# A two-layer graph network: node rows expanded by one float32 product in place of three bfloat16 ones, and smaller VectorE steps in pass two

### Which function is being tuned?

```python
# layer 0: attention over edges, 8 heads of 32
q, k, v = feat @ Wq.T + bq, feat @ Wk.T + bk, feat @ Wv.T + bv
score = clip(einsum('ehd,ehd->eh', q[dst], k[src]) / sqrt(32), -10, 10)
alpha = exp(score) / segment_sum(exp(score), dst)[dst]
x = feat + segment_sum(alpha * v[src], dst) @ Wp.T + bp
x = x + gelu(layernorm(x) @ W1.T + b1) @ W2.T + b2
# layer 1: additive attention, normalised over the source
z = leaky_relu(proj_s[src] + proj_t[dst], 0.2)
e = z @ W_attn.T
alpha = exp(e) / segment_sum(exp(e), src)[src]
out = segment_sum(feature[src] * alpha, dst) @ W_fc.T + b_fc
```

### Which lines change?

- Node rows are stored in DRAM as float32 (`part_rows`), without the split into three bfloat16 parts, and stored in double-buffered form; the loops over the five batches are unrolled on two engines. The one-hots that ScalarE makes for the expansion are float32, and one float32 product expands a tile in both passes.
- The clip of pass one is a SCALAR_TENSOR_TENSOR with a tile of -CLIP in place of a TENSOR_SCALAR with two constants.
- In pass two the low one-hot is built in four pieces and the spread of the exponentials in three, placed between the pairs; the two narrow columns of a pair are added straight from PSUM and the gathered rows into `low_dots`, in place of a copy; from the third visit on the attention vector is read from a PSUM bank.
- Buffers move: the rooms of pass one's gathers, the small tables and the statistics lie elsewhere.

The diff, cut to its core:

```diff
+LOWS = 4
...
-        part_rows = dram("part_rows", [NP, 3, CW], BF16)
+        part_rows = dram("part_rows", [NP, CW])
...
-        target = wide[:, NB:2 * NB, 0:CW]
-        parts = sb("parts", [P, W, 3, CW], BF16)
-        visit_parts = parts[:, NB:NB + 2]
+        room = sb("room", [P, ROOM])
+        visit_rows = room[:, G * P:G * P + 2 * CW].rearrange("p (o c) -> p o c", o=2)
...
-        parts_f = parts[:].rearrange("p w a c -> p (w a c)").bitcast(F32)
-        kv_at = (NB + 2) * 3 * CW // 2 + 11
-        kv_rooms = [ring_flat[:, 0:6 * 4 * C], slots[:, 0:3 * 4 * C], parts_f[:, kv_at:kv_at + 6 * 4 * C]]
-        kv_pairs = [room[:, i * 4 * C:(i + 1) * 4 * C].rearrange("p (j c) -> p j c", j=2) for room, n in zip(kv_rooms, (6, 3, 6)) for i in range(n)]
+        kv_at = G * P + 2 * CW + 12
+        kv_rooms = [ring_flat[:, 0:6 * 4 * C], slots[:, 0:3 * 4 * C], room[:, kv_at:kv_at + 4 * 4 * C], xwm_flat[:, 0:2 * 4 * C]]
+        kv_pairs = [room[:, i * 4 * C:(i + 1) * 4 * C].rearrange("p (j c) -> p j c", j=2) for room, n in zip(kv_rooms, (6, 3, 4, 2)) for i in range(n)]
         assert len(kv_pairs) == PAIRS
-        hots_t = [xwm_flat[:, 0:G * P // 2].bitcast(BF16).rearrange("p (j n) -> p j n", j=G),
-                  parts_f[:, kv_at:kv_at + G * P // 2].bitcast(BF16).rearrange("p (j n) -> p j n", j=G)]
+        hots_t = room[:, 0:G * P].rearrange("p (j n) -> p j n", j=G)
...
+        attn_bank = pa[:, C:2 * C]
...
+
+        def q_rows(it):
+            return wide[:, it % 2 * NB:(it % 2 + 1) * NB, 0:C]
+
+        def target_rows(it):
+            return wide[:, it % 2 * NB:(it % 2 + 1) * NB, 0:CW]
+
...
+        den_at = kv_at + G * P // 2
         lo_hot = spare_b[:, 2 * den_at:2 * den_at + G * P].rearrange("p (n j) -> p n j", j=G)
-        low_iota = spare_b[:, 0:G * P].rearrange("p (n j) -> p n j", j=G)
+        low_iota = spare_b[:, 2 * kv_at:2 * kv_at + G * P].rearrange("p (n j) -> p n j", j=G)
         hi_at = 2 * den_at + G * P
-        hi_hot = spare_b[:, hi_at:hi_at + G * W].rearrange("p (n j) -> p n j", j=G)
-        iota_j = spare_b[:, hi_at + G * W:hi_at + 2 * G * W].rearrange("p (n j) -> p n j", j=G)
-        hi_ex = spare_b[:, hi_at + 2 * G * W:hi_at + 5 * G * W].rearrange("p (a n j) -> p a n j", a=3, j=G)
-        ex_parts = spare_b[:, hi_at + 5 * G * W:hi_at + 5 * G * W + 3 * G].rearrange("p (a j) -> p a j", a=3)
-        ex_at = -(-(hi_at + 5 * G * W + 3 * G) // 32) * 16
+        narrow_end = R * CW + 4
+        hi_hot, iota_j = [xwm_flat[:, narrow_end + i * G * W // 2:narrow_end + (i + 1) * G * W // 2].bitcast(BF16).rearrange("p (n j) -> p n j", j=G)
+                          for i in (0, 1)]
+        hi_ex = spare_b[:, hi_at:hi_at + 3 * G * W].rearrange("p (a n j) -> p a n j", a=3, j=G)
+        ex_parts = spare_b[:, hi_at + 3 * G * W:hi_at + 3 * G * W + 3 * G].rearrange("p (a j) -> p a j", a=3)
+        ex_at = -(-(hi_at + 3 * G * W + 3 * G) // 32) * 16
         ex_v, kept, left0, left1, left2 = [spare[:, ex_at + i * G:ex_at + (i + 1) * G] for i in range(5)]
...
                 def node_parts(node, parity):
-                    sp.dma_start(visit_parts[:, bass.ds(parity, 1), :, 0:width].rearrange("p o a c -> p (o a) c"),
-                                 part_rows[bass.ds(node, P), :, 0:width]).then_inc(node_in[L], 16)
+                    sp.dma_start(visit_rows[:, bass.ds(parity, 1), 0:width].rearrange("p o c -> p (o c)"),
+                                 part_rows[bass.ds(node, P), 0:width]).then_inc(node_in[L], 16)
 
...
             def store_parts(it):
-                sp.wait_ge(split_v, (W // NB + it) * SPLITS + SPLITS + 1)
-                sp.sem_inc(sp_seen, 1)
-                sp.dma_start(part_rows[bass.ds(it * (NB * P), NB * P), :, :].rearrange("(s p) a c -> p s (a c)", p=P),
-                             parts[:, 0:NB].rearrange("p s a c -> p s (a c)")).then_inc(part_out, 16)
+                sp.dma_start(part_rows[it * NB * P:(it + 1) * NB * P, :].rearrange("(s p) c -> p s c", p=P),
+                             target_rows(it)).then_inc(part_out, 16)
...
-                    for a in range(3):
-                        mm = pe.matmul(into, hots_t[L][:, 2 * p + i, :], flat(visit_parts[:, bass.ds(parity, 1), a, 0:width]),
-                                       start=(a == 0), stop=(a == 2))
+                    mm = pe.matmul(into, hots_t[:, 2 * p + i, :], flat(visit_rows[:, bass.ds(parity, 1), 0:width]), start=True, stop=True)
                 mm.then_inc(expd[L], 1)
...
                 for s in range(NB):
                     act.wait_ge(kv_row_ready, it * NB + s + 1)
-                    act.dma_start(kv_rows[bass.ds(it * (NB * P) + s * P, P), :], stage[:, s, :]).then_inc(kv_stored[s], 16)
-                act.wait_ge(split_v, it * SPLITS + SPLITS)
-                act.sem_inc(act_seen, 1)
-                act.dma_start(part_rows[bass.ds(it * (NB * P), NB * P), :, :].rearrange("(s p) a c -> p s (a c)", p=P),
-                              parts[:, 0:NB].rearrange("p s a c -> p s (a c)")).then_inc(part_out, 16)
+                    act.dma_start(kv_rows[it * NB * P + s * P:it * NB * P + (s + 1) * P, :], stage[:, s, :]).then_inc(kv_stored[s], 16)
+                act.wait_ge(qkv_out, (it + 1) * (2 * NB) + 1)
+                act.dma_start(part_rows[it * NB * P:(it + 1) * NB * P, 0:C].rearrange("(s p) c -> p s c", p=P), q_rows(it)).then_inc(part_out, 16)
             act.wait_ge(s_small, 16 * len(SMALL))
             act.wait_ge(s_const, CONST_ALL)
...
                 act.sem_inc(act_seen, 1)
-                act.activation(hots_t[L][:, half(h), :], drow[:, h], ACT.Abs, bias=nn_tab[:, bass.ds(v, 1)]).then_inc(far[L], 1)
...
                 act.wait_ge(far[L], v * HALVES + h + 2)
-                act.activation(hots_t[L][:, half(h), :], hots_t[L][:, half(h), :], ACT.Relu, bias=1.0, scale=-1.0).then_inc(hot_t[L], 1)
...
-                    act.copy(target[:, s, 0:C], px[:, s, C:2 * C]).then_inc(na, 1)
+                    if it >= 2 and s == 0:
+                        act.wait_ge(part_out, (BATCHES + it - 1) * 16 + 1)
+                    act.copy(target_rows(it)[:, s, 0:C], px[:, s, C:2 * C]).then_inc(na, 1)
 
...
-            def split(rows, width, base, stored):
-
-                dve.wait_ge(part_out, stored * 16 + 1)
-                dve.sem_inc(dve_seen, 1)
-                for a in range(3):
-                    dve.tensor_copy(parts[:, 0:NB, a, 0:width], rows).then_inc(split_v, 1)
-                    dve.wait_ge(split_v, base + (2 * a + 1))
-                    if a < 2:
-                        dve.tensor_tensor(rows, rows, parts[:, 0:NB, a, 0:width], ALU.subtract).then_inc(split_v, 1)
-                        dve.wait_ge(split_v, base + (2 * a + 2))
...
             dve.wait_ge(s_qkv, 16 * len(QKV))
-            with dve.Fori(0, W // NB) as it:
+            for it in range(BATCHES):
                 for s in range(NB):
                     b = 2 * (s % 3)
                     dve.wait_ge(xt_used, it * NB + s + 2)
-
+                    dve.sem_inc(dve_seen, 1)
                     dve.wait_ge(kv_stored[s], it * 16 + 1)
                     dve.tensor_tensor(stage[:, s, :], px[:, b, :], bqkv[:, 0:2 * C], ALU.add).then_inc(kv_row_ready, 1)
+                    if it >= 2 and s == 0:
+                        dve.wait_ge(part_out, (it - 1) * 16 + 1)
                     dve.wait_ge(kv_row_ready, it * NB + s + 1)
                     dve.sem_inc(qkv_out, 1)
-                    dve.tensor_tensor(wide[:, s, 0:C], px[:, b + 1, 0:C], bqkv[:, 2 * C:3 * C], ALU.add).then_inc(qkv_out, 1)
-
-
-                dve.wait_ge(qkv_out, it * (2 * NB) + 2 * NB + 1)
-                split(wide[:, 0:NB, 0:C], C, it * SPLITS, it)
-
-            dve.wait_ge(split_v, W // NB * SPLITS)
+                    dve.tensor_tensor(q_rows(it)[:, s], px[:, b + 1, 0:C], bqkv[:, 2 * C:3 * C], ALU.add).then_inc(qkv_out, 1)
+
+            dve.wait_ge(qkv_out, 2 * W + 1)
+            dve.sem_inc(dve_seen, 1)
+            dve.wait_ge(part_out, BATCHES * 16 + 1)
             dve.scalar_tensor_tensor(out=moved[:, 1:VISITS], in0=n_tab[:, 0:VISITS - 1], scalar=lanes[:, 0:1], in1=n_tab[:, 1:VISITS],
                                      op0=ALU.add, op1=ALU.subtract).then_inc(moved_set, 1)
             dve.wait_ge(moved_set, 1)
...
             def clipped(v, p):
                 dve.wait_ge(red1, v * PAIRS + p + 1)
-                dve.tensor_scalar(score[:, p % FLIGHT], score[:, p % FLIGHT], CLIP, -CLIP, ALU.min, ALU.max).then_inc(clp1, 1)
+                dve.scalar_tensor_tensor(out=score[:, p % FLIGHT], in0=score[:, p % FLIGHT], scalar=CLIP,
+                                         in1=floor[:].rearrange("p (j h) -> p j h", j=2), op0=ALU.min, op1=ALU.max).then_inc(clp1, 1)
...
+                    dve.wait_ge(part_out, (BATCHES + it - 1) * 16 + 1)
+                dve.memset(target_rows(it)[:, :, C + 1:C + 2], 1.0)
...
-                if step == "low":
+                if step.startswith("low"):
```

(90 more changed lines are left out.)

1 line of the change is left out of this document (removed).

### Where does the old version spend its time?

How to read it: one execution, slowest core, us unless ns; L and a number is a source line. 1 busy time by engine, 2 the same in 40 slices (tenths; PEclk the granted TensorE clock), 3 DMA queues, 4 the chain that set the end, 5 groups by cost and what they waited for, 6 DMA issues and landing times.

```text
span 3140.6 us, 54517 instructions
## 1 busy us (share of the span) xinstructions
PE 2184.0 (70%) x11461; PEld 1567.8 (50%) x11462; DVE 2214.6 (71%) x6391; ACT 1175.9 (37%) x2751; POOL 2046.9 (65%) x1970
## 2 busy tenths in 40 slices
PE   3767777777777776999555555555555554898888
PEld 1345555555555554878333333333333333777776
DVE  4567777777777777233566666666666666999998
ACT  0056666666666664444322222222222220111111
POOL 0077777777777777400577777777777773766665
PEclk9889999999999998999756566556655655999999
DMA  4577777777777776111688888888888887888886
GB/s 132 186 229 232 235 232 235 230 232 236 233 231 236 231 235 213 49 61 57 185 242 236 247 245 248 245 247 242 247 245 247 245 240 235 270 279 274 272 265 221
DMA packets 365787, 698.83 MB, mean 223 GB/s; under 512 B 77381, under 2 KB 247103, under 8 KB 365738
## 3 DMA queue, kind: packets, MB, share of 16 engines
q0 software_dynamic: 134784, 425.63, 45.8%
q1 hardware_dynamic: 220010, 255.75, 25.9%
q10 hardware_dynamic: 10944, 16.89, 1.5%
HBM read 597.23 MB, written 100.85 MB: 222 GB/s over the span
## 4 chain that ended last, share of the span: by engine, by line
POOL 37%; issue 17%; DMA 15%; DVE 15%; PE 12%; POOLq 1%; DVEq 1%; SPq 1%; ACT 1%; ACTq 0%
POOL sb_ring L823 16%; POOL sb_w L823 9%; POOL sb_parts L823 7%; POOL sb_slots L823 5%; DVE sb_parts L1957 4%; DMA sb_slots<-kv_rows,sb_idx 4%; DMA sb_w<-narrow_rows,sb_idx 3%; PE ps_px L1037 3%; PE ps_px L1048 3%; DMA sb_ring<-kv_rows,sb_idx 2%; DMA sb_ring<-proj_rows,sb_idx 2%; PE ps_px L920 2%; PE ps_px L1064 2%; DMA sb_parts<-kv_rows,sb_idx 1%; DVE ps_px L1909 1%
## 5 line engine op out<-in xcount | busy, mean ns | idle before, releaser
L944 PE MATMUL ps_px<-sb_parts 128*128 x2430 | 534.0, 384 | 369.5 <-DVE sb_wide L1745 368.2
L944 PEld LDWEIGHTS ps_px<-sb_parts 128*128 128x128 bf16 x2430 | 287.7, 129 | 582.0 <-DVE sb_wide L1745 469.2
L823 POOL DMA_INDIRECT sb_ring<-proj_rows,sb_idx x324 | 317.6, 980 | 326.6 <-issue 325.4
L823 POOL DMA_INDIRECT sb_ring<-kv_rows,sb_idx x324 | 327.0, 1009 | 221.1 <-issue 214.7
L823 POOL DMA_INDIRECT sb_w<-narrow_rows,sb_idx x324 | 369.2, 1139 | 98.7 <-issue 93.8
L823 POOL DMA_INDIRECT sb_parts<-kv_rows,sb_idx x324 | 330.5, 1020 | 98.7 <-issue 90.8
L944 PE MATMUL ps_px<-sb_parts,sb_xwm 128*128 x2430 | 347.5, 281 | 21.4 <-DMA sb_parts<-part_rows 16.1
L957 PE MATMUL ps_pa<-sb_wide,sb_onehot 128*128 128x264 f32 x864 | 258.4, 424 | 141.8 <-DVE sb_wide L1567 124.7
L957 PE MATMUL ps_px<-sb_wide,sb_onehot 128*128 128x264 f32 x756 | 222.7, 420 | 138.6 <-DVE sb_wide L1567 135.3
L1752 DVE SCALAR_TENSOR_TENSOR sb_prod<-sb_wide,sb_attn_hi 128x256 f32<-128x256 f32 x810 | 310.5, 421 | 0.0
L1212 ACT ACTIVATE sb_parts<-sb_bits,sb_nn_tab 128x768 bf16<-128x768 int16 x135 | 126.0, 935 | 483.4 <-DMA sb_bits<-dst_short 367.7
(11 more groups left out here) (281 smaller groups left out, 4441.2 us busy)
## 6 DMA issues: line engine op xcount, KB each, us to landing
sb_bits<-dst_short SPq DMA_DIRECT2D x280, 192.0 KB, 4.8
x_edges<-sb_ring SPq DMA_DIRECT2D x54, 768.0 KB
sb_slots<-x_edges SPq DMA_DIRECT2D x54, 768.0 KB
x_edges<-sb_slots SPq DMA_DIRECT2D x27, 768.0 KB, 5.0
sb_w<-x_edges SPq DMA_DIRECT2D x27, 768.0 KB, 5.3
sb_msg<-lo_rows SPq DMA_DIRECT2D x28, 576.0 KB, 6.7
kv_rows<-sb_slots ACTq DMA_DIRECT2D x25, 256.0 KB, 2.7
sb_parts<-part_rows SPq DMA_DIRECT2D x28, 193.5 KB, 4.6
```

The source lines that it names most:

```text
L823: pool.indirect_dma_start(out=out[:, i, :], out_offset=None, in_=rows, in_offset=bass.IndirectOffsetOnAxis(ap=idx[:, 2 * p + i:2 * p + i + ...
L944: mm = pe.matmul(into, hots_t[L][:, 2 * p + i, :], flat(visit_parts[:, bass.ds(parity, 1), a, 0:width]), start=(a == 0), stop=(a == 2))
```

### How fast was the old version?

| | us |
|---|---|
| median of 3 executions | 3143.43 (3143.41 to 3151.39) |
| the profiled execution | 3142.68, span 3140.6 |

### What was expected?

GpSimd's gathers were taken to bound both edge passes, about 810 x 1.25 = 1012 us each. Gains of 25 us in pass one, 30 in pass two and 5 from the splits sum to 60 us: 3083 us, range 3035 to 3135.

### Did it help?

Faster: a run takes 1.5% less time than it did.

| | before | after |
|---|---|---|
| median, us | 3143.42 (4 runs, 3137.71 to 3151.39) | 3097.82 (4 runs, 3095.30 to 3100.99) |
| ratio | | 0.9854 (0.9834 to 0.9874) |
| span of the profiled execution, us | 3140.6 | 3096.9 |

The account below looks back on a forecast made before the run.

Parts of the forecast that it names:

- 49 us read for pass one: Pass one: gathers average about 1.01 us, 0.06 over an undisturbed 0.95, in all 49 us.
- 76 us for pass two: Pass two: gathers of the narrow rows take 61 us over the undisturbed time, the others some 15 us.
- the short instructions as a source: VectorE in both edge passes: 405 clips of 186 ns and 405 copies of 217 ns taken as the other source of gather delay.
- half of pass one's 49 us (25 us): Pass one: removing the short clip form was to win back 25 us of the gathers' 49 us.
- 40% of 76 us (30 us): Pass two: removing the copies and cutting long VectorE instructions into pieces was to win back 30 us of 76 us.
- the float32 product: TensorE: three bfloat16 products per tile of edges, 384 ns each in pass two, become one float32 product of 420 ns.
- The 5 us for the missing splits: Before and between the passes: splits leave VectorE, but TensorE sets the pace there, so only their tail counts, 5 us.

Follow-up runs that it names:

- whole_low_spread: Against the changed kernel, the low one-hot is again built in one instruction and the spread in one; 3128.38 us, ratio 0.9959 to the kernel before.
- attn_from_sbuf: Against the changed kernel, the attention vector is read from SBUF again in all visits of pass two; 3122.89 us, ratio 0.9952 to the kernel before.

### Why was the prediction right in the sum and wrong in a step?

**The main cause.** GpSimd's gathers set the pace of both edge passes, one each 0.945 + 0.30 us at best, and a gather is held to the end of a long VectorE instruction with both operands in SBUF that is already running when it starts (2.71 us beside a whole one-hot of 2.15 us, whole_low_spread; 0.94 us beside a 0.68 us multiplication that started after it). The change cut the two longest of these in pass two, the low one-hot (2157 ns into 4 x 655) and the spread of the exponentials (1331 into 3 x 546), and moved one operand of the most frequent, the product with the attention vector (421 ns, 810 times), to PSUM. What the gathers of pass two take over 0.945 us fell from 80.9 to 21.1 us, and pass two from 1092.8 to 1033.0 us. Put back alone, the whole one-hot and spread gave 3128.4 us, the attention vector in SBUF 3122.9 us, and all VectorE edits together 3147.7 us, against 3097.8 us changed and 3143.4 us before. Gathers that started inside the attention product lost 28.7 us before and 0.1 us after beside the form with one operand in PSUM, although the product's length stayed the same (421 and 414 ns).

**Right: the limit and the total.** The forecast was 3083 us and gathers as the limit; measured 3097.8 us, a gain of 45.6 us where 60 were forecast. The chance for "faster" was put at 0.84; the measured ratio, 0.9854 (0.9834 to 0.9874), is faster clear of noise, but by less than 2%. The time that gathers take over an undisturbed one was sized rightly from the page: 49 us read for pass one, 53.0 in the trace; 76 us for pass two, 80.9 in the trace.

**Wrong: the short instructions as a source.** The prediction took the clips and the narrow copies for the second source of delay and gave half of pass one's 49 us (25 us) to the new clip. Pass one gained nothing (1064.9 before, 1072.4 us after), and with the old clip and the copy back in the changed kernel pass one took 1065.8 us and the kernel 3094.3 us. The page showed them only as frequent. The trace had the culprit: of 53.0 us lost in pass one before, 51.5 came to gathers that met the message multiplication (VectorE's product of the gathered values with the exponentials, both in SBUF, 682 ns long), which the change does not touch. Slowed gathers also overlap the clip, but only because it follows the multiplication that held them. With the multiplication in two halves the loss fell from 58.1 to 36.6 us and pass one from 1072.4 to 1049.4 us.

**Mis-sized: pass two.** The forecast gave back 40% of 76 us (30 us); it was 59.8 of 80.9. Two things were missed. First, the loss falls faster than the length of the instruction: the 27 whole low one-hots of 2157 ns cost 1.27 us each (34.4 / 27; 30 gathers met them), the 108 quarters of 655 ns 0.09 us each (9.5 / 108; 42 gathers). The author's estimate takes the loss by the square of the length, as if gathers started at random moments: with the measured lengths the quarters of the low one-hot would lose 34.4 x 4 x 655^2 / 2157^2 = 12.7 us and the thirds of the spread 13.1 x 3 x 546^2 / 1331^2 = 6.6 us; the trace has 9.5 and 6.1 us. Second, the attention vector in PSUM, to which the prediction gave no term, was worth 26 us in the trace (2.7 of them one gather that ended with the low one-hot) and 25 us in the run that undid it. The errors nearly cancel: 33 us too much in pass one (25 forecast, 7.5 us longer measured), 30 us too little in pass two. That the total lay within the range is partly luck.

**Mis-sized and harmless: the float32 product.** The prediction priced it at 420 ns, one record of the page. A float32 product shows as two records (3240 for 1620 products). By busy time with overlaps counted once, expanding a tile of edges cost 258.3 / 610 = 0.42 us in a stretch of pass one before and 319.1 / 603.5 = 0.53 us after, and 534.0 / 810 = 0.66 us in pass two before against 434.5 / 628 = 0.69 us after: TensorE got no relief (2184.0 to 2279.0 us busy). It cost nothing either, since gathers set the pace: 30 tiles at 0.69 us are 21 us of a visit of pass two whose 30 gathers take at least 30 x 1.245 = 37 us. The granted clock in pass one was 0.95 before and 0.97 after (160 to 1250 us), and in pass two rose from 0.60 to 0.75; with the VectorE edits undone it was 0.71 and the kernel no faster than before.

**The edges.** The 5 us for the missing splits did not show: the time to the first gather and the dense part moved by +1.4 and +1.3 us. VectorE was relieved (from 19.5 to 13.4 us busy in 50 us of the dense part), but TensorE, busy for 47.5 of these 50 us in both kernels, set the pace. With all four VectorE edits undone the kernel was 0.25% slower than before; in its trace pass one (+3.6 us), the dense part (+1.3 us) and pass three (+4.7 us) were longer. Pass three is 3 to 5 us longer in every kernel with the new buffers. After the change its gathers themselves take 1.9 us more and the pauses between them 2.9 us; the cause was not tested. In part of it VectorE waited longer for the low rows' DMA (3.1 against 1.1 us in 300 us).

### What carries over to other kernels?

Where GpSimd's gathers set the pace, look for the VectorE instructions that are long and have both operands in SBUF: put one operand in PSUM if a bank has room (the loss beside the attention product fell from 28.7 to 2.5 us), or cut the instruction (the low one-hot in quarters, 34.4 to 9.5 us; the spread in thirds, 13.1 to 6.1 us; the message multiplication in halves, 58.1 to 36.6 us). To find them, take the gathers that are longer than the shortest ones and ask what VectorE was running when they started, not what they overlapped. The float32 product on TensorE, which does not set the pace, gained nothing here (1.0025 with all four VectorE edits undone), nor did the new forms of the clip and the copy (3094.3 us without them, 3097.8 us with them); what counted was what VectorE's instructions did to the gathers.

### What did the runs show of the hardware?

- A gather on GpSimd is held by a VectorE instruction of the kinds below that is already running when it starts: 2.71 us beside a whole one-hot of 2.15 us (whole_low_spread, 1943.27 us). Its end comes 0.945 - 0.125 us after the instruction's end, 0.82 us in that timeline. An instruction that starts later does not hold it: 0.94 us with a 0.68 us multiplication that started 0.07 us after it, and 0.95 us where it started 0.22 us after it (after, 610.75 and 606.80 us). Where the instruction starts between 0.05 us before and 0.04 us after the gather's start, both cases occur in the seven traces.
- Holding: TENSOR_TENSOR with both operands in SBUF, float32 (58.1 us lost by 268 gathers, after) or bfloat16 (34.4 us by 30, before), SCALAR_TENSOR_TENSOR of float32 with both in SBUF (28.7 us by 260, before), and a copy of 128x3840 bfloat16 within SBUF (all 5 gathers that fell into it in the seven traces, 1.8 us each on average). Not holding: TENSOR_TENSOR with one operand in PSUM (1173 gathers, none lost more than 0.02 us), SCALAR_TENSOR_TENSOR with one in PSUM (0.1 us lost by 228 gathers, after), and a TENSOR_REDUCE of 675 ns from SBUF (0.1 us by 111 gathers, after). The two kernels that differ only in one operand's place, after and attn_from_sbuf, lost 2.5 and 24.2 us beside the attention product in pass two.
- In pass three a TENSOR_SCALAR of 128x128 float32 within SBUF also slowed 92 of the 160 gathers that met it, by 9.1 us in all (after). No run took this apart.
- The dense part varied from 301.0 to 319.5 us between kernels that share its code, with a granted clock of 0.92 and 0.89 in its stretch; a difference of 10 us in a total needs the pass times beside it.
